# A third pair of weight chunks by seven products, and one ring of six slots for all weights

### Which function is being tuned?

```python
xn = layernorm(x)
s = silu(xn @ w_gate.T)                     # 2752 units
idx = top_k(-abs(s), 1376)                  # the smaller half of each row ...
s[rows, idx] = 0                            # ... is set to zero
attn = (s * (xn @ w_up.T)) @ w_down.T
h = relu(xn @ up_w) ** 2                    # 2048 units
shared = h @ down_w
latent = (xn @ fc1_w) @ expert_w.T * sum(top_k(xn @ gate_w, 2))
ffn = layernorm(shared + latent @ fc2_w) * gamma + beta
y = x + attn + ffn
```

### Which lines change?

Gate chunk 4 and up chunk 4 become a third pair: interleaved plainly in the first block, by seven products in the later ones. Their sum with signs of the gate is taken after the products (`sign_up`). The ring has six slots for every granule. The 31 bits of the search get two or three granules each in place of three, and in every fourth bit VectorE counts one tile and ScalarE three. The shared steps 2 and 3 are interleaved by halves; in the later blocks the remainder of the hidden values is made on GpSimd; the latent values lie in another region.

```diff
-EXTRA = 4
-FAST = 2
+PAIRS = [(("gate", 0), ("gate", 1)), (("gate", 2), ("gate", 3)), (("gate", GC - 2), ("up", GC - 2))]
+FAST = len(PAIRS)
-PRODUCT_BANK = [[4, 6, 0, 2, 4, 6, 0], [2, 4, 6, 4, 6, 0, 2]]
+PRODUCT_BANK = [[4, 6, 0, 2, 4, 6, 0], [2, 4, 6, 4, 6, 0, 2], [4, 6, 0, 4, 6, 0, 2]]
-_gates = [(("gate", GC - 1), HK), (("gate", GC - 2), HK)]
+_tail = (("gate", GC - 1), HK)
-          (("hidden", 2), HK), (("hidden", 3), HK), (("up", GC - 2), HK), (("shared", 2), HK), (("shared", 3), HK)]
+          (("hidden", 2), HK), (("hidden", 3), HK), (("shared", 2), HK), (("shared", 3), HK)]
+VECTOR_TILES = [range(1) if k % 4 == 3 else range(2) for k in range(BITS)]
+STEP_AT = [sum(2 if i % 4 == 1 else 3 for i in range(k)) for k in range(BITS + 1)]
...
+        at = [m for m, g in enumerate(found) if g.step in (("shared", 2), ("shared", 3))]
+        found[at[0]:at[-1] + 1] = [found[m] for m in sorted(at, key=lambda m: (found[m].k // HALF, m))]
...
-        self.search_at = {end[_gates[1][0]] + LAG + 1 + 3 * k: k for k in range(BITS)}
+            last = end["fast", FAST - 1, len(PRODUCTS) - 1]
+            self.fast_at = {end["fast", p, q] + FAST_LAG: (p, q) for p in range(FAST) for q in range(len(PRODUCTS))
+                            if end["fast", p, q] + FAST_LAG < last + 2}
+            self.fast_at.update({last + 2: (FAST - 1, 5), last + 3: (FAST - 1, 6)})
+            self.signs_at[last + 4] = (FAST - 1, 6)
+            first = last + 5
+        self.search_at = {first + STEP_AT[k]: k for k in range(BITS)}
-        self.hidden_at = {end[("hidden", i)] + LAG + 1 + 2 * t: (i, t) for i in range(SC) for t in range(TILES)}
+        self.hidden_at = {end[("hidden", i)] + LAG + 1 + (2 if i < 2 else 1) * t: (i, t) for i in range(SC) for t in range(TILES)}
...
-        _s = _order[(_m - PLANS[_b].start["fast", 0, 0]) % (RING + EXTRA)]
+    _s = _g % RING
...
-        latent = [over("latent0", [P, LK, N], F32R, u_at + 2 * HK * N * 4), over("latent1", [P, LK, N], F32R, rows_at)]
+        latent = [over("latent0", [P, TILES, HID], F32R, acc_at)[:, :, N:], over("latent1", [P, LK, N], F32R, rows_at)]
-        w_more = over("w_more", [P, EXTRA, 2, N], F32R, u_at + 8 * N * 4)
...
+                        if b:
+                            pool.wait_ge(squared, b * SC * TILES + i * TILES + t + 1)
+                            pool.tensor_tensor(hidden[1][:, n, :], squares[:, n, :], hidden[0][:, n, :],
+                                               ALU.subtract).then_inc(hidden_lo, 1)
...
-                    if q in (2, 4, 5, 6):
+                    if q in (2, 6) or q in (4, 5) and PAIRS[p][1][0] == "gate":
...
+            def sign_up(b):
+                ks = slice(4 * (GC - 2), 4 * (GC - 1))
...
+                dve.scalar_tensor_tensor(out=prod[:, ks, :, :], in0=positive[:, ks, :, :], scalar=-1.0,
+                                         in1=prod[:, ks, :, :], op0=ALU.add, op1=ALU.mult).then_inc(up_signed, 1)
...
-                    if m - SQUARE_LAG - 1 in plan.hidden_at:
+                    if b == 0 and m - SQUARE_LAG - 1 in plan.hidden_at:
```

More of the change, by code:

```diff
@@ L67 @@
 Granule = namedtuple("Granule", "step k key tiles opens closes source")
-_gates = [(("gate", GC - 1), HK), (("gate", GC - 2), HK)]
+_tail = (("gate", GC - 1), HK)
 _rest = [(("latent", 0), HK), (("hidden", 0), HK), (("hidden", 1), HK),
           (("routed", 0), LK), (("routed", 1), LK), (("shared", 0), HK), (("shared", 1), HK),
-          (("hidden", 2), HK), (("hidden", 3), HK), (("up", GC - 2), HK), (("shared", 2), HK), (("shared", 3), HK)]
+          (("hidden", 2), HK), (("hidden", 3), HK), (("shared", 2), HK), (("shared", 3), HK)]
 _rest += [(("up", c), HK) for c in range(GC - 2)]
 _rest += [(("out", 0), GK), (("out", 1), GK)]
-SET = {("gate", c): c % 2 for c in range(2 * FAST)}
-SET.update({name: s % 2 for s, (name, n) in enumerate(_gates + _rest)})
+SET = {name: s for pair in PAIRS for s, name in enumerate(pair)}
+SET.update({name: s % 2 for s, (name, n) in enumerate([_tail] + _rest)})
 GROUPS = [GC - 2, GC - 1, *range(GC - 2)]
@@ L85, in _first_pair @@
     for n in range(4 * HALF):
-        c, k = 2 * p + n % 4 // 2, n // 4 + n % 2 * HALF
-        found.append(Granule(("pair", p), n, ("gate", c), range(TILES), k == 0, n // 4 == HALF - 1 and n % 2 == 1,
-                             (("gate", c), k)))
+        name, k = PAIRS[p][n % 4 // 2], n // 4 + n % 2 * HALF
+        found.append(Granule(("pair", p), n, name, range(TILES), k == 0, n // 4 == HALF - 1 and n % 2 == 1, (name, k)))
     return found
@@ L100, in _fast_pair @@
             else:
-                source = (("gate", 2 * p + int(right[2]) - 1), k + HALF * (int(right[1]) - 1))
+                source = (PAIRS[p][int(right[2]) - 1], k + HALF * (int(right[1]) - 1))
             found.append(Granule(("fast", p), HALF * q + k, ("fast", p, q), range(2), k == 0, k == HALF - 1, source))
@@ L115, in __init__ @@
         self.later = later
-        found = []
-        if later:
-            found += _plain(*_gates[0])
+        found = _plain(*_tail) if later else []
         for p in range(FAST):
             found += _fast_pair(p) if later else _first_pair(p)
-        for step in _gates[later:] + _rest:
+        for step in ([] if later else [_tail]) + _rest:
             found += _plain(*step)
+        at = [m for m, g in enumerate(found) if g.step in (("shared", 2), ("shared", 3))]
+        found[at[0]:at[-1] + 1] = [found[m] for m in sorted(at, key=lambda m: (found[m].k // HALF, m))]
         self.granules = found
@@ L133, in __init__ @@
         self.read_at = {end[key] + LAG: key for key in end if key[0] in ("gate", "latent", "routed", "shared")}
+        self.read_up_at = {end[key] + (2 if key[1] in (0, GROUPS[-1]) else LAG): key for key in end if key[0] == "up"}
         if later:
-            del self.read_at[end[_gates[0][0]] + LAG]
-            self.read_at[end[_gates[0][0]] + FAST_LAG] = _gates[0][0]
-        self.read_up_at = {end[("up", g)] + (2 if g in (0, GROUPS[-1]) else LAG): ("up", g) for g in range(GC - 1)}
-        self.search_at = {end[_gates[1][0]] + LAG + 1 + 3 * k: k for k in range(BITS)}
[L140 to L144, removed]
+            del self.read_at[end[_tail[0]] + LAG]
+            self.read_at[end[_tail[0]] + FAST_LAG] = _tail[0]
+            last = end["fast", FAST - 1, len(PRODUCTS) - 1]
+            self.fast_at = {end["fast", p, q] + FAST_LAG: (p, q) for p in range(FAST) for q in range(len(PRODUCTS))
+                            if end["fast", p, q] + FAST_LAG < last + 2}
+            self.fast_at.update({last + 2: (FAST - 1, 5), last + 3: (FAST - 1, 6)})
+            self.signs_at = {end["fast", p, q] + FAST_LAG + 3: (p, q) for p in range(FAST - 1) for q in (5, 6)}
+            self.signs_at[last + 4] = (FAST - 1, 6)
+            first = last + 5
+        else:
+            first = end[_tail[0]] + LAG + 1
+        self.search_at = {first + STEP_AT[k]: k for k in range(BITS)}
+        self.search_from, self.search_end = first, first + STEP_AT[BITS]
+        order = [GC - 1, 1, 0, 3, 2, 4] if later else list(range(GC))
+        self.signs_before = {c: i + (i > order.index(GC - 1)) for i, c in enumerate(order)}
+        self.mask_at = {max(self.search_end + 1 + i, end[("up", g)] + LAG + 1 if g < GC - 2 else 0): g
                         for i, g in enumerate(GROUPS[:-1])}
@@ L159, in __init__ @@
         self.tokens_load += [out1 + 7, out1 + 11]
-        if later:
-            self.fast_at = {end[("fast", p, q)] + FAST_LAG: (p, q) for p in range(FAST) for q in range(len(PRODUCTS))}
-            self.signs_at = {end[("fast", p, q)] + FAST_LAG + 3: (p, q) for p in range(FAST) for q in (5, 6)}
 TURN_AFTER = [5, 9, 13, 17]
@@ L254, in highs @@
     return 2 * TILES + b * HIGHS + HIGH_FROM[kind] + n
-NV = TILES // 2
-NS = TILES - NV
-VECTOR_TILES, SCALAR_TILES = range(NV), range(NV, TILES)
+SCALAR_TILES = [range(len(tiles), TILES) for tiles in VECTOR_TILES]
 SQUARE_LAG = 2
@@ L270 @@
 SLOT, BEFORE, LOADS = [], [], []
-_last, _loads, _next = {}, [0] * (RING + EXTRA), 0
+_last, _loads = {}, [0] * RING
 for _g, (_b, _m) in enumerate(STREAM):
[L273 to L277, removed]
-        _s = _order[(_m - PLANS[_b].start["fast", 0, 0]) % (RING + EXTRA)]
[L279 to L282, removed]
+    _s = _g % RING
     SLOT.append(_s)
@@ L328, in sum_count, with counts_before @@
     return len(SUM_ORDER) * (b - 1) + SUM_ORDER.index((i, j)) + 1
+FAST_SILUS = 4 * (GC - 1)
 MAG_STEPS = (GC - 1) + 4
 def searched(k):
-    return 1 + k * (2 + NV)
+    return 1 + sum(2 + len(tiles) for tiles in VECTOR_TILES[:k])
+def counts_before(k):
+    return sum(len(tiles) for tiles in SCALAR_TILES[:k])
 SEARCHES = searched(BITS) + TILES + 4
@@ L376, in program @@
         squares = over("squares", [P, HK, N], F32, u_at + HK * N * 4)
-        latent = [over("latent0", [P, LK, N], F32R, u_at + 2 * HK * N * 4), over("latent1", [P, LK, N], F32R, rows_at)]
-        assert 2 * HK * N + LK * N <= (GK - 2) * TILES * P
```

(66 more changed lines are left out.)

### What does the profiler show before the change?

The page is one execution under the profiler, slowest core; times in us unless marked ns, Lnnn a source line. Parts: engine busy times, 40 slices in busy tenths (PEclk is TensorE's granted clock), DMA queues, the critical chain, the costliest instruction groups (busy, mean ns, idle before and its releaser), DMA issues.

```text
span 2343.4 us, 27578 instructions
## 1 busy us (share of the span) xinstructions
PE 2330.9 (99%) x10576; PEld 1940.5 (83%) x10576; DVE 1602.3 (68%) x1797; ACT 1054.3 (45%) x1199; POOL 710.4 (30%) x598
## 2 busy tenths in 40 slices
PE   8999999999999999999999999999999999999999
PEld 6888888888888888888888888888888888888887
DVE  4349999976255999876235699986723478997650
ACT  3248776133244877602124586740213368773010
POOL 5467878796450101040034010104004301000500
PEclk9999999999999999999999999999999999999999
DMA  7798889879886665655777666665667765556555
GB/s 284 283 391 293 292 271 324 292 241 316 279 294 199 193 195 192 214 191 187 235 247 245 208 193 194 194 210 189 206 218 259 251 192 195 194 193 213 183 189 180
DMA packets 182020, 545.83 MB, mean 233 GB/s; under 512 B 19328, under 2 KB 28544, under 8 KB 181888
## 3 DMA queue, kind: packets, MB, share of 16 engines
q1 hardware_dynamic: 181888, 544.06, 69.2%
HBM read 419.14 MB, written 124.85 MB: 232 GB/s over the span
## 4 chain that ended last, share of the span: by engine, by line
PE 99%; DMA 0%; DVE 0%; POOL 0%; DVEq 0%; ACT 0%; issue 0%
PE bank L880 32%; PE bank L882 32%; PE bank L881 32%; PE bank L900 2%; PE bank L891 1%; PE bank L973 0%; PE bank L974 0%; DMA rows<-x_dram 0%; DVEq L1035 0%; POOL expert L650 0%; DVE stats L1034 0%; POOL fc L654 0%; DVE acc L1275 0%; ACT expert L815 0%; DVE mv L1036 0%
## 5 line engine op out<-in xcount | busy, mean ns | idle before, releaser
L1204 DVE TENSOR_SCALAR_CACHE_REDUCE junk_v<-mag,cand 128x2816 bf16<-128x2816 f32 x248 | 780.3, 3146 | 8.8
L729 ACT ACTIVATE junk_s<-mag,cand 128x2816 uint8<-128x2816 f32 x248 | 655.6, 2644 | 222.6 <-DVE cand L1196 202.1
L880 PE MATMUL bank<-w,tok 128*128 128x512 f32 (+1 forms) x1108 | 426.3, 385 | 0.0
L882 PE MATMUL bank<-w,tok 128*128 128x512 f32 (+1 forms) x1108 | 424.9, 384 | 0.0
L881 PE MATMUL bank<-w,tok 128*128 128x512 f32 (+1 forms) x1108 | 424.8, 383 | 0.0
L679 POOL TENSOR_TENSOR w<-raw,w 128x512 fp32r<-128x512 f32 (+1 forms) x196 | 268.6, 1374 | 77.3 <-ACT w L717 67.6
L880 PE MATMUL bank<-w,prod_t 128*128 128x512 f32 x672 | 269.4, 401 | 0.0
L691 POOL TENSOR_TENSOR squares<-squares 128x512 f32<-128x512 f32 x64 | 69.0, 1078 | 640.4 <-ACT hidden L809 640.3
L882 PE MATMUL bank<-w,prod_t 128*128 128x512 f32 x672 | 262.8, 391 | 0.0
L881 PE MATMUL bank<-w,prod_t 128*128 128x512 f32 x672 | 261.9, 390 | 0.0
L880 PE MATMUL bank<-tok,w 128*128 128x512 f32 x640 | 249.0, 389 | 0.0
(11 more groups left out here) (140 smaller groups left out, 3307.4 us busy)
## 6 DMA issues: line engine op xcount, KB each, us to landing
w<-split_w SPq DMA_DIRECT2D x546, 512.0 KB, 4.2
split_w<-w SPq DMA_DIRECT2D x196, 512.0 KB, 4.9
w_more<-split_w SPq DMA_DIRECT2D x42, 512.0 KB, 4.9
w<-mixed_w SPq DMA_DIRECT2D x78, 256.0 KB, 3.2
rows<-x_dram SPq DMA_DIRECT2D x32, 512.0 KB, 5.2
raw<-w_down_dram SPq DMA_DIRECT2D x44, 256.0 KB, 4.0
raw<-w_up_dram SPq DMA_DIRECT2D x40, 256.0 KB, 3.5
w<-split_w SPq DMA_DIRECT2D x24, 392.0 KB, 3.7
```

The lines of the kernel that those rows point to most:

```text
L729: act.activation(junk_s[:, :, :], mag[:, :, t, :], ACT.Sign, scale=-1.0, bias=cand[:, t:t + 1], accum_out=cnt[:, t:t + 1]).then_inc(counte ...
L880: pe.matmul(out, left[0], right[0], start=first, stop=False)
L882: return pe.matmul(out, left[1], right[0], start=False, stop=last)
L1204: dve.tensor_scalar(junk_v[:, :, :], mag[:, :, t, :], cand[:, t:t + 1], float(1 - (GATED - KEPT)), ALU.is_lt, ALU.add, accum_out=cnt[:, t: ...
```

### How fast was the old version?

| | |
|---|---|
| Time, median of 3 runs | 2346.05 us (2345.66 to 2346.59) |
| Profiled execution, its own time | 2345.21 us |
| Its span in the trace | 2343.4 us |
| TensorE busy | 2330.9 us (99%), 10,576 matmuls |
| VectorE busy | 1602.3 us (68%) |
| ScalarE busy | 1054.3 us (45%) |
| GpSimd busy | 710.4 us (30%) |
| Moved by DMA | 545.83 MB, mean 233 GB/s |

### Faster or slower?

Change in run time: +2.2%.

The kernel takes 2399.01 us, median of four runs (2394.55 to 2401.51), beside 2345.86 us for the kernel before: a ratio of 1.0223, with a 95% interval of 1.0207 to 1.0240. It is slower by 53 us where 2335 us was forecast.

A forecast was written before the change was run, and what follows sets the result against it. The prediction took TensorE as the bound: 2346.05 us less 16.3 us of matmuls gives 2329.8 us; about 5 us of ring waits and at most a few tenths in the first block lead to 2335 us, range 2329 to 2347 us.

The forecast's parts named there:

- The matmuls saved: Three later blocks: seven products save 24 matmuls each, 72 in all, at 0.226 us, 16.3 us.
- the search was expected to hold: Threshold search: four bits get 11 granules (29.8 us) and need 26.8 us, ScalarE 80% busy; no loss expected.
- The up chunk no longer ahead of the last shared steps: First block, raised with the experiments: its loss comes from the up chunk's absence there, whatever the search does; no chance given.
- Short waits of the ring, 5 us: Seven-product steps, six slots: 5.2 us of work before hand-overs against 6.8 us; about 0.55 us for each of nine pairs.
- The first block's third pair, "a few tenths of a us": First block: a third pair adds mixed stores where DMA engines are 96% busy; at most a few tenths of a us.
- The strongest way to slower that the prediction named: Shorter ring: 36 mixed products each waiting 0.7 us lose 25 us, about 2355 us; slower by over 0.2% had chance 0.09.

### Why was the prediction wrong?

**The matmuls saved were right.** The prediction put 72 matmuls at a pace of 0.226 us, 16.3 us, and 2329.8 us without new waits. With ten slots and a search relieved of half its counting, the three later blocks take 1753.0 us where they took 1768.2, 15.2 us less; with ten slots, three granules for every bit and two tiles on each engine 15.9 us less. So 2399.0 us holds 69.2 us of loss, taken off in this order: the search 46.1 us (2399.0 to 2352.9 when only its counting is halved), the ring of weight slots 16.6 us (2352.9 to 2336.3 with ten slots as well; 18.7 us with the counts whole), and what remains, 6.5 us.

**Main cause, and the step that failed: the search was expected to hold.** The kernel lost most of its time because the threshold search, counted by VectorE and ScalarE beside TensorE, no longer kept up with its place in the list: 46.1 us return when its counting is halved and nothing else moves. For four bits the prediction set 11 granules (of twelve matmuls, 2.71 us each), 29.8 us, against 26.8 us, the sum of the counts alone. The timeline after the change has two full bits in a row: 6.85 us with two tiles on each engine (the threshold tried is in use at 357.17, the next one at 364.02) and 8.83 us with three on ScalarE (364.02 to 372.85). On ScalarE a count of 2.64 us follows the one before by 2.83 us, an accumulator read and a hand-over included, and two small VectorE operations close each bit. Four bits are 3 x 6.85 + 8.83 = 29.4 us of 29.8, before ScalarE and VectorE do anything else; with 12 granules and two tiles each they had been 27.4 of 32.5 us.

Over the whole search it is as tight. The up chunk that became part of a pair had stood inside the search's stretch of the list; now it stands ahead, so the search starts eight granules later and has to end ahead of the same masks: 85 granules, 230 us, where it had 93, 252 us. By the two periods 31 bits take 24 x 6.85 + 7 x 8.83 = 226 us; at two tiles each they need 31 x 6.85 = 212. By this estimate 40 us to spare became 4. With two tiles on each engine for every bit and the short steps kept, 18 us to spare, 26.4 us came back; three granules for every bit besides won no more (24.3 us). The other 20 of the 46.1 us came back only with less counting than the kernel had before; how they divide between the shorter stretch and the new order of steps was not tried.

The two engines also read the hidden and shared products in the same order, 2.0 to 2.5 us for four tiles, so the search falls behind and takes those reads with it. Before the change VectorE (the third busy time of the row below) was already busy for 97.7 of the 100 us from 200 to 300 us, in the first block's search, and for 92 of the 100 us, in the second block's, from which the prediction read ScalarE's 80%:

```profile
200.00:300.00 100.00, 100.00 (x443) 82.81 (x442) 97.73 (x88) 77.00 (x72) 81.05 (x82) 1.00 0.86 290
```

The wide margin that ScalarE's busy time suggested isn't there: the two engines wait for each other in every bit, and a shared wait is not spare time.

**What the backlog cost differs by block.** In the later blocks, ScalarE's late reads of the hidden products and VectorE's late shared sums stop TensorE six times, for at most 2.2 us each. In the first block GpSimd also splits the raw weights for TensorE; it stood 20 us on the squares of a hidden chunk that ScalarE read 20 us after it was finished, and TensorE then lacked weights for 9.3 us in one wait. About 11 of the 46.1 us are TensorE's clock, which fell after such waits (figures at the end); with the counts halved it did not fall. The first block went from 575.2 to 613.2 us, and to 581.6 with the counts halved. Its last hidden steps took 43.5 us before, 58.0 after and 43.5 with halved counts; its last shared steps 43.7, 52.9 and 43.5.

The Trainium skill, "TensorE: Matmul & The Clock Gate" (section "Architectural detail: the array is 16× 32×32, not 1× 128×128"), says that the queues of ScalarE and VectorE are strictly first in, first out. The trace agrees as far as it goes: the hidden read, ready at 352.1 us, ran at 372.3, after all the counts that stand ahead of it.

**The up chunk no longer ahead of the last shared steps** was a rival while three granules and two tiles on each engine for every bit left 27 us of loss in the first block. Halved counts took the waits there away with the order of the steps unchanged, so the missing chunk alone costs nothing that shows; it is the room that a late search had used. With a full search that room counts: at three granules and two tiles, the pace of before, the first block's last shared steps still took 53.7 us. That kernel won 24 us and not 46, since the first block's search also ended later and 16 us of masks stood ahead of the read of the third up chunk, a new wait of 7.1 us.

**Short waits of the ring, 5 us: the right mechanism, mis-sized.** With six weight slots in place of ten, a mixed weight (a stored sum) has 6.8 us from its slot's freeing to its use. The prediction set 5.2 us against that: a load of 3.2, ScalarE's rounding of 0.63 and GpSimd's remainder of 1.32 us; for hand-overs and ScalarE's reads it put 0.55 us a pair, with no row behind it. The ring measured 16.6 us, 0.46 us for each of 36 mixed products. TensorE stops three times in this one, after the change, and the second fence is the chain of work there (start, length):

```profile
763.06 0.50 PE L896 MATMUL bank<-w,sums 128*128 128x512 f32 x1 [0.99 <-POOL w L688]
...
766.53 0.50 PE L896 MATMUL bank<-w,sums 128*128 128x512 f32 x1 [0.47 <-POOL w L688]
...
768.75 0.50 PE L896 MATMUL bank<-w,sums 128*128 128x512 f32 x1 [0.55 <-POOL w L688]
```

```profile
755.25 5.75 DMA w<-mixed_w
761.02 0.64 ACT w L856
761.73 6.97 POOL w L688 x4
```

The first stop is the load's. From issue to usable are 5.75 + 0.64 + about 1.3 = 7.7 us. This is one of the slowest; the first mixed load after four full ones took 4.2 us as the median of 27, against 3.0 for all. The other two stops are GpSimd's: the last two of its four remainders took 2.26 us each, the first two 1.3, and TensorE needs one every 1.36 us. Over all nine pairs, with halved counts and six slots, TensorE began mixed weights 12.8 us late in sum (first matmul of each, against the pace): 8.5 us at the third and fourth weights of each pair's first mixed product, which ScalarE, with product reads ahead, rounded 1.2 and 0.6 us after they had landed and whose remainders took 2.0 us (means), and 3.2 us at the first weight of its third one, whose load took 4.8 us. So the remainder with the reads ahead of it was the larger error and the load the smaller; neither was changed alone. The strongest way to slower that the prediction named, this ring at 25 us, was the second cause, not the first.

**The first block's third pair, "a few tenths of a us": about 6.5 us.** With halved counts and ten slots the first block still takes 581.4 us for 575.2 before. TensorE's waits there are on GpSimd's splits and ScalarE's gate reads, before 200 us. Between 100 and 200 us ScalarE's splits wait 51 us in total for stores of split weights to free slots (59 us after the change, 19 before it). That the stores of the third pair's sums are to blame was argued from this and not tried.

### What carries over to other kernels?

A step that two engines share is priced by its period, read from one result to the next in the timeline, and not by the sum of its longest operations; what else stands in those engines' order comes on top. When work is moved or taken off the bound engine, what runs beside it loses that time: here the search lost 22 us of its stretch, and a neighbour 97.7% busy that cost nothing before became the chain. And work that happens to stand between a product and its use may be the room that a late neighbour lives on.

### What did the runs show of the hardware?

Small VectorE operations can stretch while GpSimd runs. The two that close a bit, after the change, in the first block's search (205 to 440 us, GpSimd splitting weights) and in the second block's (800 to 1080 us, GpSimd less used); minimum, median and maximum ns:

```profile
L1223 DVE SCALAR_TENSOR_TENSOR cand<-cand,refused x27: 161/164/1303, 209.9 to 435.4; 128x4 int32<-128x4 int32 x27
L1220 DVE TENSOR_SCALAR refused<-cnt x27: 157/422/1260, 209.7 to 434.5; 128x4 int32<-128x4 f32 x27
```

```profile
L1223 DVE SCALAR_TENSOR_TENSOR cand<-cand,refused x30: 161/164/164, 810.5 to 1040.4; 128x4 int32<-128x4 int32 x30
...
L1220 DVE TENSOR_SCALAR refused<-cnt x31: 159/170/1054, 810.3 to 1049.2; 128x4 int32<-128x4 f32 x31
```

The one that began at 355.88 us took 1.26 us and ended at 357.14, with GpSimd's operation of 355.83 to 357.11 us. So a bit in the first block can be 1.1 us longer than the 6.85 us above, which adds to a backlog there. The Trainium skill, "GPSIMD Engine Reference" (section "1. Specifications"), says that GpSimd shares its SBUF interfaces with VectorE and that VectorE instructions in a 2-port perf mode or with two SBUF inputs contend there; the trace agrees for the operation that has two (L1223), with 0.16 us against 1.26 us. The one with a single input (L1220) stretched as well, to a median of 0.42 us against 0.17; no run shows in which mode it ran.

TensorE's granted clock fell where it had been kept waiting: its mean after the change was 0.85 from 350 to 400 us, the stretch with the wait of 9.3 us, so part of it ran at the lower of its two levels, 1.2 GHz. There one matmul follows the other by 0.43 us, where the pace was 0.226:

```profile
389.26 0.63 PE L898 MATMUL bank<-w,hidden 128*128 128x512 f32 x1
389.69 0.63 PE L896 MATMUL bank<-w,hidden 128*128 128x512 f32 x1
```

After the change 56 matmuls ran so, six stretches of 31 us in all, which cost about 56 x 0.2 = 11 us beside the waits themselves. In both kernels with halved counts the mean over the span was 1.0.
